# Cross attention on one core: two units' values' products in one burst

### What does this kernel compute?

```python
B, S, C = 8, 512, 640          # HEADS = 20, HD = 32
q = _heads(hidden_states @ to_q_w)
...
def _sdpa(q, k, v):            # scale = 1/sqrt(HD)
    s = jnp.einsum('bhqd,bhkd->bhqk', q, k) * scale
    p = jax.nn.softmax(s, axis=-1)
    return jnp.einsum('bhqk,bhkd->bhqd', p, v)
...
out = out @ to_out_w + to_out_b
out = (out + residual) / RESCALE
```

### Which lines change?

Units are taken in pairs. Each pair's values' products follow one another, into the two halves of the same four banks; ScalarE copies both out with one instruction. The scores of u+2 follow the burst, those of u+3 stand behind the queries and the output tile. The transposed probabilities have two buffers, and the values' buffer moves to the end of the place of the key weights, so that its clearing waits for the last keys. Output tiles alternate between banks 5 and 0, and the last units are ordered anew.

```diff
-SBANK, OBANK, LATE_V_BANK = 0, 0, 1
-VBANK, QBANK = 4, 4
+SBANK, VBANK, QBANK = 0, 4, 4
+SLOT_BANK = (5, 0)
...
-V_BANK = [2, 3, 5, 6, 7] + 5 * [LATE_V_BANK]
+V_BANK = [2, 3, 5, 6, 7, 1, 5, 0, 5, 0]
...
-STAGES = 7
+STAGES = 8
...
-            nc.gpsimd.memset(vq_s[:, :, :, :, :], 0.0).then_inc(vq_zero, 1)
+            pool.wait_ge(k_ready, 2 * G)
+            nc.gpsimd.memset(arena[:, vq_at:vq_at + vq_n].bitcast(F32), 0.0).then_inc(vq_zero, 1)
...
+            for u in range(-2, UNITS, 2):                     # GpSimd
                 if unit(u):
                     attention_lo(u)
+                    attention_lo(u + 1)
+                if unit(u + 2):
+                    normalise(u + 2, 0)
+                    normalise(u + 2, 1)
+                    for n in x_tiles(u):
+                        x_lo(n)
...
+            def attention_whole(u):                           # ScalarE
+                act.wait_ge(pv_ready, u + 2)
+                if u >= 2:
+                    act.wait_ge(al_done, u)
+                nc.scalar.activation(both_by_quadrant(a_whole[:, :, :]), values_psum(), ACT.Copy).then_inc(pv_moved, 1)
+                act.wait_ge(pv_moved, u // 2 + 1)
...
+            for u in range(0, UNITS, 2):
+                attention_whole(u)
                 attention_hi(u)
+                attention_hi(u + 1)
...
                 exponentials(u + 2, 0)
                 exponentials(u + 2, 1)
                 move_queries(u + 3)
...
+                exponentials(u + 3, 0)
+                exponentials(u + 3, 1)
...
+            for u in range(-2, UNITS - 2, 2):                 # VectorE
...
+                for j in slot_tiles(u - 1):
+                    output(j, j, slot_bank(j))
+                probabilities(u + 2)
                 for i in range(2):
+                    transpose(u + 2, i)
...
+                for j in slot_tiles(u):
+                    output(j, j, slot_bank(j))
+                probabilities(u + 3, WO_DVE[1:] if u == WO_UNIT else ())
+                for i in range(2):
+                    transpose(u + 3, i)
...
                     pe.wait_ge(q_moved, u)                    # TensorE, queries(u)
                     if u >= 3:
-                        pe.wait_ge(pv_moved, u - 2)
+                        pe.wait_ge(pv_moved, (u - 3) // 2 + 1)
...
-            for u in range(UNITS - 3):
+            for u in range(0, UNITS - 2, 2):
                 attend(u)
+                attend(u + 1)
                 scores(u + 2)
                 queries(u + 3)
-                for n in V_IN.get(u, ()):
-                    values(n)
-                if u - G >= 0:
-                    output(u - G)
...
+                slot(u)
+                scores(u + 3)
+                if unit(u + 4):
+                    queries(u + 4)
+                    slot(u + 1)
+            for j, _ in LAST_SLOTS:
+                output(j)
+            last_output(0, range(0, G - 2))
             attend(UNITS - 2)
...
             attend(UNITS - 1)
+            for n in range(1, 4):
+                last_output(n, range(0, G - 2))
             for n in range(4):
-                last_output(n, range(G - 1, G))
+                last_output(n, range(G - 2, G))
```

More of the change, by code:

```diff
@@ L80, in cross_attention @@
         wk_at = wva_at + wva_n
-        wq_at = wk_at + wk_n
+        vq_at = wk_at + wk_n - (wva_n - x_n)
+        wq_at = vq_at + vq_n
         arena = sbuf("arena", [P, wq_at + w_n], F32R)
@@ L91, in cross_attention @@
         wq_s = part(wq_at, w_n, "p (s k n) -> p s k n", s=2, k=G)
-        x_s = (part(wk_at, x_n, "p (s k t) -> p s k t", s=2, k=G),
+        x_s = (part(vq_at - x_n, x_n, "p (s k t) -> p s k t", s=2, k=G),
                part(wva_at, x_n, "p (s k t) -> p s k t", s=2, k=G))
-        a_s = (part(wk_at + x_n, x_n, "p (s k t) -> p s k t", s=2, k=G),
+        a_s = (part(wva_at + x_n, x_n, "p (s k t) -> p s k t", s=2, k=G),
                part(0, x_n, "p (s k t) -> p s k t", s=2, k=G))
         wo_s = part(x_n, w_n, "p (s k n) -> p s k n", s=2, k=G)
-        assert x_n <= wva_n and x_n + w_n <= wva_at and 2 * x_n <= wk_n
+        assert x_n <= wva_n and x_n + w_n <= wva_at and wva_at + 3 * x_n <= vq_at
+        vq_s = part(vq_at, vq_n, "p (b e i n) -> p b e i n", b=2, e=2, i=3)
         keys_s = sbuf("keys", [P, G, CTX], F32)
         q_s = sbuf("queries", [P, 2, S], F32)
-        vq_s = sbuf("values", [P, 2, 2, 3, C // 2], F32)
-        a_whole = sbuf("attention", [P, S], F32)
+        a_whole = sbuf("attention", [P, 2, S], F32)
         work = sbuf("work", [P, STAGES * C], F32)
@@ L107, in cross_attention @@
         prob = (work[:, 0:PCOLS], work[:, PCOLS:2 * PCOLS])
-        pT = work[:, 2 * PCOLS:3 * PCOLS].rearrange("p (i t n) -> p i t n", i=2, t=TT)
-        assert 3 * PCOLS + C <= STAGES * C
+        pT = work[:, 2 * PCOLS:4 * PCOLS].rearrange("p (b i t n) -> p b i t n", b=2, i=2, t=TT)
+        assert 4 * PCOLS <= STAGES * C
         xstage = sbuf("xstage", [P, XSLOTS, S], F32)
@@ L114, in cross_attention @@
         LATE = UNITS - G
-        late = [xstage[:, 0, :], xstage[:, 1, :], work[:, 3 * PCOLS:3 * PCOLS + S],
+        late = [xstage[:, 0, :], xstage[:, 1, :], xstage[:, 2, :],
                 prob[0][:, 0:S], prob[0][:, S:2 * S]]
@@ L145, in cross_attention @@
         pv_ready, pv_moved = sem("pv_ready"), sem("pv_moved")
-        ah_done, al_done, al_last = sem("ah_done"), sem("al_done"), sem("al_last")
+        ah_done, al_done = sem("ah_done"), sem("al_done")
         o_ready, out_done = sem("o_ready"), sem("out_done")
@@ L177, in unit, with slot_tiles, slot_bank @@
             return 0 <= u < UNITS
+        def slot_tiles(u):
+            return (0, 1) if u == 5 else (u - 4,) if 6 <= u <= UNITS - 4 else ()
+        def slot_bank(j):
+            return j if j < 2 else SLOT_BANK[j % 2]
         def heads(ap):
@@ L191, in rows8, with both_by_quadrant @@
             return t[:, i * 8:(i + 1) * 8].rearrange("p (t e) -> p t e", e=2)
-        def by_quadrant(ap):
-            return ap.rearrange("p (t q c) -> p q t c", t=TT, q=Q4)
+        def both_by_quadrant(ap):
+            return ap.rearrange("p i (t q c) -> p q (i t) c", t=TT, q=Q4)
         def values_psum():
-            return psum[:, VBANK:VBANK + Q4, 0:P].rearrange("p q (t c) -> p q t c", t=TT)
+            return psum[:, VBANK:VBANK + Q4, 0:2 * P].rearrange("p q (t c) -> p q t c", t=2 * TT)
         block = stack.enter_context(nc.Block())
@@ L231, in load_values @@
                         at = b * KEYS + key
-                        sp.dma_start(vq_s[32 * q + row:32 * q + row + count, b % 2, e, i, :],
+                        sp.dma_start(vq_s[32 * q + row:32 * q + row + count, b % 2, e, i, :].bitcast(F32),
                                      v_rows[at:at + count, e, :]).then_inc(vq_in[b % 2], 16)
@@ L262, in _ @@
                 b, g = u // G, u % G
-                if u - 6 >= 0:
-                    store_tile(u - 6)
+                for j in slot_tiles(u - 1):
+                    store_tile(j)
                 for n in x_tiles(u + 1):
@@ L297, in _ @@
                 load_residual(j)
-            for j in range(UNITS - 7, LATE):
+            for j in range(LATE - 2, LATE):
                 store_tile(j)
@@ L331, in attention_lo @@
                 pool.wait_ge(ah_done, u + 1)
-                nc.gpsimd.tensor_tensor(a[:, LO, u % G, :], a_whole[:, :], a[:, HI, u % G, :].bitcast(F32),
+                nc.gpsimd.tensor_tensor(a[:, LO, u % G, :], a_whole[:, u % 2, :], a[:, HI, u % G, :].bitcast(F32),
                                         ALU.subtract).then_inc(al_done, 1)
@@ L344, in wo_lo @@
                                         wo_s[:, HI, k, :].bitcast(F32), ALU.subtract).then_inc(wol_pool, 1)
-            for u in range(-2, UNITS - 3):
-                if unit(u + 1):
-                    normalise(u + 1, 1)
+            for u in range(-2, UNITS, 2):
                 if unit(u):
                     attention_lo(u)
-                if u == WO_UNIT:
[L352 to L365, removed]
+                    attention_lo(u + 1)
[4 more added lines that the diff above has]
+                        x_lo(n)
+                if u == WO_UNIT:
+                    for k in WO_POOL:
+                        wo_lo(k)
+                if unit(u + 3):
+                    normalise(u + 3, 0)
+                    normalise(u + 3, 1)
+                    for n in x_tiles(u + 1):
+                        x_lo(n)
         @block.scalar
@@ L401, in move_queries @@
                 nc.scalar.activation(q_s[:, u % 2, :], psum[:, QBANK, :], ACT.Copy).then_inc(q_moved, 1)
-            def attention_hi(u):
[L404 to L413, removed]
+            def attention_whole(u):
[4 more added lines that the diff above has]
+                act.wait_ge(pv_moved, u // 2 + 1)
+            def attention_hi(u):
+                nc.scalar.activation(a_s[u // G % 2][:, HI, u % G, :], a_whole[:, u % 2, :], ACT.Copy
```

(134 more changed lines are left out.)

### What does the profiler show before the change?

The page is one execution under the profiler, slowest core; times in us unless marked ns, Lnnn a source line. Parts: engine busy times, 40 slices in busy tenths (PEclk is TensorE's granted clock), DMA queues, the critical chain, the costliest instruction groups (busy, mean ns, idle before and its releaser), DMA issues.

```text
span 462.3 us, 15313 instructions
## 1 busy us (share of the span) xinstructions
PE 455.1 (98%) x6833; PEld 380.0 (82%) x6833; DVE 317.1 (69%) x486; ACT 180.3 (39%) x302; POOL 198.7 (43%) x165
## 2 busy tenths in 40 slices
PE   8999999989999999999999999999999999999997
PEld 8999898878768788878888788878888788887886
DVE  5862273766987777767777677767777677776623
ACT  6864132544733333434343343433344343322300
POOL 3000023665846554465545654455544654344310
PEclk9999999999999999999999999999999999999999
DMA  8994211222733234332433234323442333111513
GB/s 302 368 323 164 59 59 32 78 74 76 246 97 87 91 113 120 94 89 94 128 109 88 69 117 139 93 69 97 126 123 71 89 92 91 57 47 48 179 74 115
DMA packets 32524, 53.02 MB, mean 115 GB/s; under 512 B 5195, under 2 KB 12843, under 8 KB 32427
## 3 DMA queue, kind: packets, MB, share of 16 engines
q1 hardware_dynamic: 32458, 52.05, 35.8%
HBM read 39.96 MB, written 13.70 MB: 116 GB/s over the span
## 4 chain that ended last, share of the span: by engine, by line
PE 95%; DVE 2%; DMA 1%; POOL 1%; ACT 1%; issue 0%; SPq 0%
PE psum L627 59%; PE psum L685 12%; PE psum L662 9%; PE psum L615 8%; PE psum L571 7%; DMA work<-wk 1%; DVE work L488 1%; DVE smax L486 1%; DVE arena L473 1%; POOL arena L338 1%; DVE work L505 0%; ACT arena L375 0%; DVE ssum L494 0%; ACT arena L420 0%; ACT queries L401 0%
## 5 line engine op out<-in xcount | busy, mean ns | idle before, releaser
L627 PE MATMUL psum<-arena 128*128 128x512 f32 (+1 forms) x1215 | 285.5, 391 | 2.2 <-POOL arena L338 1.2
L627 PEld LDWEIGHTS psum<-arena 128*128 128x128 f32 x1215 | 222.7, 188 | 50.8 <-issue 1.9
L326 POOL TENSOR_TENSOR work<-work,ssum 128x616 f32<-128x616 f32 x80 | 97.8, 1227 | 141.1 <-DVE ssum L496 141.1
L505 DVE STREAM_TRANSPOSE work<-work 128x640 f32<-128x640 f32 x80 | 67.1, 840 | 42.3 <-PE psum L685 41.4
L397 ACT ACTIVATE work<-work 128x616 f32<-128x616 f32 x80 | 57.7, 721 | 91.5 <-DVE work L488 91.5
L486 DVE TENSOR_REDUCE smax<-psum 128x8 f32<-128x616 f32 x80 | 63.6, 795 | 22.4 <-PE psum L662 22.4
L332 POOL TENSOR_TENSOR arena<-attention,arena 128x512 fp32r<-128x512 f32 x39 | 50.5, 1295 | 53.5 <-ACT arena L413 53.5
L411 ACT ACTIVATE attention<-psum 128x512 f32<-128x512 f32 x39 | 23.3, 597 | 121.8 <-PE psum L685 121.8
L488 DVE TENSOR_TENSOR work<-psum,smax 128x616 f32<-128x616 f32 x80 | 64.0, 800 | 2.7
L685 PE MATMUL psum<-work,values 32*32 32x128 f32 x3840 | 59.4, 278 | 1.1 <-ACT queries L401 1.1
L494 DVE TENSOR_REDUCE ssum<-work 128x8 f32<-128x616 f32 x80 | 59.9, 749 | 0.0
(11 more groups left out here) (23 smaller groups left out, 123.4 us busy)
## 6 DMA issues: line engine op xcount, KB each, us to landing
xstage<-xT SPq DMA_DIRECT2D x37, 256.0 KB, 4.3
io<-xT SPq DMA_DIRECT2D x35, 256.0 KB, 3.8
outT<-io SPq DMA_DIRECT2D x35, 256.0 KB, 2.8
values<-v_scratch SPq DMA_DIRECT2D x96, 40.0 KB
work<-wk SPq DMA_DIRECT2D x8, 320.0 KB, 4.5
work<-wv SPq DMA_DIRECT2D x8, 320.0 KB, 5.3
work<-ctxT SPq DMA_DIRECT2D x8, 308.0 KB, 4.4
work<-xT SPq DMA_DIRECT2D x8, 256.0 KB, 3.6
```

Of the source, the lines that this page charges most:

```text
L326: nc.gpsimd.tensor_tensor(p, p, rows8(ssum, i).unsqueeze(3).broadcast_to([P, TT, 2, KEYS]), ALU.mult).then_inc(norm_done, 1)
L505: nc.vector.transpose(pT[:, i, :, :].rearrange("p t n -> p (t n)"), half_prob(u, i)).then_inc(tr_done, 1)
L627: last = nc.tensor.matmul(psum[:, bank, cols], w[:, a, k, m * P:(m + 1) * P], moving[:, c, k, cols], start=(k == 0 and i == 0), stop=(k == ...
```

### How long did it take before?

| | |
|---|---|
| profiled execution | 464.32 us, span 462.3 us |
| TensorE products / weight loads | 455.1 us (98%) / 380.0 us (82%) |
| VectorE, GpSimd, ScalarE | 317.1 (69%), 198.7 (43%), 180.3 us (39%) |
| chain that ended last | TensorE 95%, VectorE 2% |
| VectorE per half unit, mean | maximum 795 ns, subtraction 800, sum 749, transpose 840 |
| ScalarE exponential, GpSimd normalisation, mean | 721 ns, 1227 ns |
| output tile's eviction (VectorE), mean | 750 ns |

### What happened to the run time?

The edit cost 6.4% of the run time.

The changed kernel takes 494.63 us (median of 4 runs, 493.51 to 498.07), against 465.54 us for the kernel before in the same comparison: 1.0639 times as long, 95% interval 1.0577 to 1.0701. Each ratio in this text is worked out over the fast runs of both kernels, which all runs here are, and not from the two medians. The forecast was 461.3 us. The profiled span grew from 462.3 to 493.1 us, by 30.8 us.

The account below looks back on a forecast made before the run. TensorE, busy 98% of the span, was taken to bound the kernel. Idle saved -3.9, wait for the copy +2.0 and early waits -1.6 summed to -3.5 us, giving 461.3 us, range 457.0 to 465.5 us.

Parts of the forecast that it names:

- TensorE's own stream sets the time: Whole kernel: TensorE is busy 98% of the span, so only what changes its stream or makes it wait counts.
- The step that failed: Entries into values' products and scores: one idle of 0.20 us goes per pair, with 20 pairs about 3.9 us.
- The saving itself: Steady stage: of idles of 0.35 and 0.20 us before weight loads, one 0.20 goes per pair, about 3.9 us.
- The joint copy of the values: Behind each burst: 1024 elements instead of 512 take 1.03 us, starting 0.11 us into scores that cover 1.06 us.
- The wait that it makes: The next projection, writing the values' bank, waits for the copy: about 0.1 us a pair, over 19 pairs 2 us.
- the two terms that should have left 0.1 us a pair in favour: Steady stage: -3.9 us for one 0.20 us idle less per pair, +2.0 us for the wait on the copy.
- The early waits: First units: TensorE waits 1.2 us for x's low half, 0.7 us for output weights; some 1.6 us should go.
- The wait for moved queries: TensorE's wait for moved queries stays; no size given.
- The strongest way to the other side: Second unit's probabilities late or VectorE held back: each pair waits 0.5 us, about 471 us; chance of slower 0.14.
- The chain put at 7.7 us: Second unit's probabilities, from its scores' end: about 7.7 us, against 7.1 us of projections and 1.3 us of first unit's products.

### Why was the prediction wrong?

The main cause: two units' values' products in one burst are 384 TensorE instructions in 2.7 us, more than one 256-instruction block of code, and the next block isn't there in time. TensorE stood still for 15.3 us where nothing but its own code could hold it, and the half clock behind these stops cost another 15.3 us of busy time: 30.6 of the 30.8 us by which the span grew. Each of the twelve stops ended 1.2 to 1.5 us after a packet of code had landed.

Three runs moved the place of the code alone, by waits that are already satisfied, put among the wide products. With a block edge just ahead of each burst and one at its instruction 251 to 254, all 18 bursts from the second to the last but one ran through, and the clock was full from 118 to 500 us. With two edges laid into each burst, so that a whole block lay inside it, every burst from the third on stopped, 27.6 us in total, nearly all at the instruction where the edge was put. With half a block of padding put in once, the stops moved to the other pairs. These three kernels were slower than the changed one (550.0, 577.6 and 503.2 us), as the padding itself costs time, so they show the cause and not its price. The price is shown by a run without padding: with nine wide products put between the two units' values' products, nothing else of the change undone, the time fell from 494.6 to 474.3 us.

Point by point:

- **That TensorE's own stream sets the time** was right, and it is why the loss came in full.
- **The step that failed** was to price the burst by the idle that it saves, one 0.20 us a pair, on the tacit footing that twice as many instructions run through at the rate of the half. What was read off the kernel before held for 192 such instructions and the 64 of the scores behind them, 256 in all and less dense at their end; it could not show what 384 do. The sum put the coming of the code at nothing; the runs showed 15.3 us of stops in its place, and as much again by the half clock. The code queue's 54 packets, 0.88 MB, stood on the page before the change, too, but unpriced, since no wait there pointed to them.
- **The saving itself** was near its size, though not worth the sum's 3.9 us (twenty times the 0.20 us that it read would be 4.0): the burst takes 2.67 us to the start of its scores, against twice 1.41, so 0.15 us a pair went, not 0.20.
- **The joint copy of the values**, from PSUM, was sized at 1.03 us and took 1.02. The wait that it makes was put at 0.1 us a pair and is about 0.2: the wide products start 1.28 us behind the scores' start instead of 1.06; 0.15 us of that lie between the copy's end and the first wide product, which the sum left out. So the two terms that should have left 0.1 us a pair in favour cancel: an undisturbed pair takes 19.09 us against 19.01.
- **The early waits** for the low half of x and for the output weights were 1.2 and 0.7 us, and 1.6 us of them were to go. 0.9 us went: the wait for the output weights is gone, that for the low half of x came back in a later unit (1.0 us). The wait for moved queries was to stay and fell from 1.1 to 0.7 us. In the kernel before it is this row (total us, times, longest us):

```profile
PE psum L685 <- ACT queries L401: 1.1, 1, 1.1
```

- **The strongest way to the other side** was named wrongly. It was to be the second unit's probabilities, too late for the burst. They are in time: in the pair whose burst starts at 260.41 us the last transpose ends at 260.94, and the second unit's products, the first that need it, begin half a burst after its start, at about 261.5. The chain put at 7.7 us (the means it was added up from make 8.0) took 7.5, from the end of the scores at 253.42. A time above the range was seen as 471 us by this road; 494.6 us came by one that the forecast did not have.

The time from an edge to the next block being usable varies with three things that the trace shows: in the ten bursts with 3.2 to 4.1 us the packet of code started 0.8 to 1.6 us after the first edge, took 0.9 to 1.4 us, and the products went on 1.2 to 1.5 us after it had landed. It also shows why, with edges laid around the bursts, the last one, behind the changed tail, still stopped for 1.4 us at instruction 254, where the 18 before it with the same edges did not: its packet started 0.6 us after the edge and took 1.9 us, where the others' had started 0.5 to 2.4 us before the edge.

What stays open: why a packet starts when it does, late in the tail above all, and why one stop of 1.42 us left the clock full when eight others of 1.15 to 2.06 us did not.

### What carries over to other kernels?

Before small matrix products are gathered into a longer run, count instructions, not only microseconds: a weight load and a product of 32x32 are two, and here 256 of them went by in 1.8 us while the next block of code took 3.2 us or more in most bursts that stopped. A stall that the profile puts down to "issue", in the midst of like instructions and at places a multiple of one number apart in the stream, points to code, and the place of the wide products, which last long per instruction, is the means against it. Price such a stall with the clock that falls behind it, which here doubled the loss.

### What did the runs show of the hardware?

- A code block of TensorE is 256 instructions (54 packets, 0.88 MB for 13,824 instructions; 63 and 62 packets for 16,112 and 16,015). In ten of the twelve bursts of the changed kernel that stopped, the next block was usable 3.2 to 4.1 us after the edge was passed; in the others, 2.2 us with the edge at instruction 25 and 5.1 us in the tail, with the edge ahead of the burst. A dense run of 256 ending in the scores did not stop in the kernel before, nor did bursts of 384 with one edge near their middle (247 to 256) and the one before it ahead of their first product, but for the one in the tail of the kernel with edges laid around its bursts.
- A packet of code that has landed is not yet usable: in the changed kernel and the five made from it, all 49 stops without a releaser ended 1.2 to 1.6 us after a code packet had landed.
- Of the nine stops of 1.15 to 2.06 us in the changed kernel eight were followed by a stretch at 1.2 GHz (a mean of 0.57 in the 4 us from 202 us on), and one was not (1.42 us from a burst at 157.3 us, clock 1.00). A stop need not come from code: with the burst divided by a whole output tile, a wait of 4.2 us for ScalarE was followed by such a stretch, and 17 such waits of 0.9 to 1.1 us were not. The Trainium skill ("Advanced Engine Details and Errata", section "Clock Domains") has TensorE's clock gated to 1.2 GHz when idle; the trace agrees, in that up to the tail the clock fell only behind stops of TensorE: with the burst divided by nine wide products, and with the edges laid around the bursts, the profiled mean was 0.996 and 0.997.
- A wait on a semaphore already reached is not free on TensorE: 128 instructions of such waits a pair, up to three ahead of one wide product, made the pair 4.8 us longer, 37 ns each in the mean.
